# A graph network on one core: which operand of the weighted products is stationary

### What does this kernel compute?

```python
# layer 1
msg = xw[src_f] * norm[:, None]
out = jax.ops.segment_sum(msg, dst_f, num_segments=N) + b
return jnp.tanh(out)
# layer 3
msgs = edge_val[:, None] * ego_embed[edge_src]
neighbor_embed = jax.ops.segment_sum(msgs, edge_dst, num_segments=n)
add_embed = jax.nn.leaky_relu((ego_embed + neighbor_embed) @ W_gc.T + b_gc)
wise_embed = jax.nn.leaky_relu(ego_embed * neighbor_embed @ W_bi.T + b_bi)
```

### Which lines change?

The block of weights becomes the stationary side (128x128) and the features the moving one (128x64). All 98 products of a target tile add into one 128x64 result, by nodes. `sum_pair`, its matrix `fold` and its semaphores go; VectorE copies 128x64 instead of 128x128, and the tail reads the copy `sm` instead of PSUM.

```diff
             def take_sums(n, par, multiplied, times):
                 dve.wait_ge(multiplied, times)
-                nc.vector.tensor_copy(msum[:, par, :], M[par][:, 0:P]).then_inc(L[n].taken, 1)
+                nc.vector.tensor_copy(sm[:, par, :], M[par][:, 0:D]).then_inc(L[n].taken, 1)
...
-            def sum_pair(n, q):
-                pe.wait_ge(L[n].taken, q * 2 + (2 + n * T))
-                if n == GCN:
-                    pe.wait_ge(L[n].source, q + (PAIRS - 1))
-                else:
-                    pe.wait_ge(L[n].v0, q + BI * PAIRS)
-                for t in (0, 1):
-                    summed = nc.tensor.matmul(E1[:, t * D:(t + 1) * D], msum[:, t, :], fold[:, :], start=True, stop=True)
-                summed.then_inc(L[n].summed, 1)
-
...
             def weigh_hi(par, tile, source, hi):
-                side = D * (hi % 2)
-                return nc.tensor.matmul(M[par][side:side + D, 0:P], source[:, hi, :], tile,
-                                        start=(hi < 2), stop=(hi >= T - 2))
+                return nc.tensor.matmul(M[par][:, 0:D], tile, source[:, hi, :], start=(hi == 0), stop=(hi == T - 1))
...
-                    summed = E1[:, 0:2 * D].rearrange("p (t c) -> p t c", c=D)
-                    dve.wait_ge(L[BI].summed, q1)
-                    nc.vector.tensor_tensor(cat[:, :, 0:D], own(X, q), summed, ALU.add).then_inc(L[BI].both, 1)
-                    nc.vector.tensor_tensor(cat[:, :, D:2 * D], own(X, q), summed, ALU.mult).then_inc(L[BI].both, 1)
+                    dve.wait_ge(L[BI].taken, q * 2 + (2 + BI * T))
+                    nc.vector.tensor_tensor(cat[:, :, 0:D], own(X, q), sm[:, :, :], ALU.add).then_inc(L[BI].both, 1)
+                    nc.vector.tensor_tensor(cat[:, :, D:2 * D], own(X, q), sm[:, :, :], ALU.mult).then_inc(L[BI].both, 1)
...
-                            pieces = [add_up, turn, mix]
+                            pieces = [turn, mix]
```

More of the change, by code:

```diff
@@ L174, in dense @@
         ones = sb("ones", [P, 1])
-        fold = sb("fold", [P, D])
         w0_raw = sb("w0_raw", [D, 2, D])
@@ L212, in dense @@
         xt = sb("xt", [D, 2 * P])
-        msum = sb("msum", [P, 2, P])
         th = sb("th", [P, 2, D])
@@ L238, in dense @@
         c_w0 = sem("c_w0")
-        c_fold = sem("c_fold")
         c_x = sem("c_x")
@@ L338, in __init__ @@
                 if n == GCN:
-                    self.summed = sem("summed")
                     self.lo_hot = sem("lo_hot")
@@ L350, in __init__ @@
                     self.both = sem("both")
-                    self.summed = sem("summed_last")
         L = []
@@ L478, in _ @@
         def _(pool):
-            for signal in (L[GCN].summed, L[GCN].source, L[GCN].tanh, L[GCN].plane1, L[GCN].left1, L[GCN].plane2,
+            for signal in (L[GCN].source, L[GCN].tanh, L[GCN].plane1, L[GCN].left1, L[GCN].plane2,
                            L[GCN].left2, L[GCN].plane3):
                 pool.sem_inc(signal, PAIRS)
-            for signal in (L[BI].v3, L[BI].turned, L[BI].feats, L[BI].mixed, L[BI].summed, L[BI].both):
+            for signal in (L[BI].v3, L[BI].turned, L[BI].feats, L[BI].mixed, L[BI].both):
                 pool.sem_inc(signal, 3 * PAIRS)
@@ L647, in _ @@
             dve.wait_ge(c_ident, 14)
-            nc.vector.tensor_tensor(fold[:, :], ident[:, 0:D], ident[:, D:2 * D], ALU.add).then_inc(c_fold, 1)
             dve.wait_ge(c_w0in, 16 * 3)
@@ L944, in gcn_gap @@
                                 dve.wait_ge(L[n].xn, q + n * PAIRS)
-                                dve.wait_ge(L[n].summed, q1)
+                                dve.wait_ge(L[n].taken, q * 2 + (2 + n * T))
                                 nc.vector.scalar_tensor_tensor(
-                                    v[:, :, :], own(XS, q), FILL, E1[:, 0:2 * D].rearrange("p (t c) -> p t c", c=D),
+                                    v[:, :, :], own(XS, q), FILL, sm[:, :, :],
                                     ALU.mult, ALU.add).then_inc(L[n].v0, 1)
@@ L1065, in _ @@
             pe.wait_ge(c_ident, 14)
-            pe.wait_ge(c_fold, 1)
             pe.wait_ge(p_hot, 2)
@@ L1205, in step_of @@
                         if n == GCN:
-                            if u == 13 and 0 in pairs:
-                                sum_pair(n, pairs[0][0])
                             if u == 14 and 2 in pairs:
@@ L1212, in step_of @@
                                 q, q1 = pairs[3]
-                                if st.within(0, T + 4):
-                                    pe.wait_ge(L[n].v0, q + (2 + n * PAIRS))
                                 mix_pair(n, q1, w2_sb[:, :])
@@ L1246, in step_of @@
                             q1 = held(pe, q + 1 + n * PAIRS)
-                            def add_up():
-                                sum_pair(n, q)
                             def turn():
@@ L1267, in step_of @@
                                 product = product_of(st, tile, hi)
-                                if hi in (20, 48, 76) and pieces:
+                                if hi in (48, 76) and pieces:
                                     pieces.pop(0)()
```

### What did one profiled run look like?

One profiled execution on the slowest core, in us unless ns is written; L12 is line 12 of the kernel. 1 busy time (PEld: TensorE's weight loads), 2 busy tenths in 40 slices (PEclk: granted clock), 3 DMA queues, 4 the chain that ended last, 5 costly groups with the idle time before them and its releaser, 6 DMA issues.

```text
span 7319.4 us, 244005 instructions
## 1 busy us (share of the span) xinstructions
PE 6226.8 (85%) x109827; PEld 5366.7 (73%) x109827; DVE 3518.0 (48%) x6114; ACT 2842.5 (39%) x3811; POOL 121.0 (2%) x121
## 2 busy tenths in 40 slices
PE   4488898889888888888888888888999888888887
PEld 3366666666677777777777777777999877777777
DVE  5755555555576666666676666661111111111111
ACT  1477777777644444444454445450000000000000
POOL 3300000000000000000000000000000000000000
PEclk6699999999999999999999999998999999999999
DMA  6544444444455555555555555559999899999998
GB/s 138 202 199 182 199 190 190 182 199 186 177 233 216 225 216 216 220 229 211 219 230 229 225 216 233 222 218 381 399 398 397 368 424 422 421 425 418 419 420 368
DMA packets 219259, 1987.45 MB, mean 272 GB/s; under 512 B 91219, under 2 KB 138227, under 8 KB 142931
## 3 DMA queue, kind: packets, MB, share of 16 engines
q1 hardware_dynamic: 168432, 1946.27, 64.2%
q0 software_dynamic: 6272, 19.27, 0.9%
q10 hardware_dynamic: 43619, 6.77, 0.6%
HBM read 1004.06 MB, written 978.09 MB: 271 GB/s over the span
## 4 chain that ended last, share of the span: by engine, by line
PE 74%; DMA 12%; issue 8%; ACT 3%; DVE 2%; ACTq 1%; SPq 0%; DVEq 0%
PE main L1150 28%; PE main L1146 24%; PE form L1168 19%; DMA big<-weights 11%; ACT big L584 2%; PE mixed_ps L1142 1%; PE turned_ps L1123 1%; PE mixed_ps L1131 1%; PE form L1090 1%; ACT hot L549 0%; DVE hot L878 0%; PE form L1083 0%; DMA planes_d<-plane_st 0%; DMA big<-counts 0%; DVE big L717 0%
## 5 line engine op out<-in xcount | busy, mean ns | idle before, releaser
L584 ACT ACTIVATE big<-form 128x784 bf16<-128x784 f32 (+1 forms) x3136 | 2546.6, 823 | 1907.2 <-PE form L1168 1761.3
L1168 PE MATMUL form<-hot 64*128 64x98 bf16 x50176 | 1722.4, 208 | 508.5 <-issue 370.7
L1168 PEld LDWEIGHTS form<-hot 64*128 64x128 bf16 x50176 | 1254.3, 96 | 1007.2 <-issue 633.6
L1150 PE MATMUL main<-big,XS 128*64 128x128 f32 x19208 | 1559.9, 287 | 91.6 <-issue 91.4
L1146 PE MATMUL main<-big 128*128 128x192 bf16 x16072 | 1592.0, 249 | 22.9 <-DMA big<-counts 21.7
L875 DVE TENSOR_TENSOR hot<-iota_bf,code_tile 128x1568 bf16<-128x1568 bf16 x784 | 764.0, 975 | 1657.4 <-PE form L1168 1652.8
L1150 PE MATMUL main<-big,X 128*64 128x128 f32 x19208 | 1179.6, 283 | 252.3 <-DMA big<-weights 152.5
L1146 PEld LDWEIGHTS main<-big 128*128 128x128 bf16 x16072 | 1274.6, 99 | 139.2 <-issue 22.8
L1150 PEld LDWEIGHTS main<-big,XS 128*64 128x64 f32 x19208 | 1209.1, 141 | 216.4 <-issue 103.4
L1150 PEld LDWEIGHTS main<-big,X 128*64 128x64 f32 x19208 | 1115.1, 142 | 297.2 <-issue 147.3
L887 DVE TENSOR_TENSOR hot<-hot,code_tile 128x1568 bf16<-128x1568 bf16 x1176 | 1099.6, 967 | 0.0
(11 more groups left out here) (143 smaller groups left out, 1751.8 us busy)
## 6 DMA issues: line engine op xcount, KB each, us to landing
weights<-big SPq DMA_DIRECT2D x98, 6272.0 KB, 18.2
big<-weights SPq DMA_DIRECT2D x196, 3136.0 KB, 23.6
counts<-big SPq DMA_DIRECT2D x98, 3136.0 KB, 10.8
big<-counts SPq DMA_DIRECT2D x132, 1568.0 KB, 8.5
hot<-counts SPq DMA_DIRECT2D x64, 1568.0 KB, 8.3
codes<-hot SPq DMA_DIRECT2D x7, 2240.0 KB, 9.4
code_tile<-codes SPq DMA_DIRECT2D x98, 160.0 KB, 2.2
code_tile<-codes SPq DMA_DIRECT2D x98, 64.0 KB, 2.2
```

Source lines behind the costliest of these rows:

```text
L584: nc.scalar.activation(A[st.j % 2][:, :, u * UNIT:(u + 1) * UNIT].rearrange("p t (c e) -> p t c e", e=2), F[u % 2][:, :, :].rearrange("p e ...
L1150: return nc.tensor.matmul(M[par][side:side + D, 0:P], source[:, hi, :], tile, start=(hi < 2), stop=(hi >= T - 2))
L1168: formed = nc.tensor.matmul(F[u % 2][:, e, c * P:c * P + T], one_lo[par][rows, col, :], marks[rows, col, :], start=(k == 0), stop=(n == ED ...
```

### How long did it take before?

| what | value |
|---|---|
| median of 3 runs | 7309.69 us (7306.48 to 7319.13) |
| profiled execution | 7321.15 us, span 7319.4 us |
| PE busy | 6226.8 us (85%) |
| DVE busy | 3518.0 us (48%) |
| ACT busy | 2842.5 us (39%) |
| L1150, XS (GCN): PE busy, instructions | 1559.9 us, 19208 |
| L1150, X (BI): PE busy, instructions | 1179.6 us, 19208 |
| L1150, X (BI): idle before, of which DMA of the weights | 252.3 us, 152.5 us |
| chain of waits: L1150, L1146, L1168, DMA of the weights | 28%, 24%, 19%, 11% |

### Faster or slower?

Run time went up by 57.0%.

The kernel after took 11475.55 us (median of 3 runs, 11430.73 to 11544.82) against 7309.69 us: 1.570 times as long, 95% interval 1.560 to 1.580. The profiled execution has a span of 11428.9 us, 4110 us more than before.

A forecast was written before the change was run, and what follows sets the result against it. TensorE was taken to bound the second layer, and to replace the loads as the limit of the last. 7310 us before, +880 for the second layer and +650 for the last, gave 8840 us, range 8680 to 8990.

The forecast's parts named there:

- The load paces the pass, from 57 to 106 ns: Weighted products of the second and last layers: the stationary side's load, now 128x128, sets a pass's time, 57 to 106 ns.
- The shorter moving side gives nothing back: Same products: cutting the moving side from 128 to 64 columns saves no time, since the load sets the pace.
- In the last layer TensorE becomes the limit, with some gaps and lowered clock, which was 0.94 before, +650 us: Last layer: 21.5 us of TensorE work a strip exceeds 15.3 us of loads; 2110 us against 1500, +650 with gaps and clock.
- Second layer: +940 us for the passes, -29 for the small sums, -30 for gaps, +880 us: Second layer: 19,208 passes 49 ns dearer, +940 us; 49 small sums gone, -29; issue gaps shrinking, -30; together +880.
- The stated way to be faster, a wide load hidden behind the moving columns: Second and last layers: pass stays near 57 ns, only the second layer's small sums go, 7280 us; chance of faster 0.04.

### Why was the prediction wrong?

The prediction had the direction and the price of a pass, and missed the size: 8840 us (8680 to 8990) against 11475.55. The main cause of the measured outcome is in two parts. The larger is TensorE's clock. Gaps in the engine's work, though not every one, lower it from 1.00 to 0.50 (2.4 to 1.2 GHz), and a product with a 128-column float32 load and 64 moving columns does not bring it back: the granted clock was 0.50 through the whole last layer, 0.94 before. With the moving side doubled to 128 columns, the loads left as they were, the kernel took 8744.72 us, the clock 0.99 in that layer. By the spans (11429, 8743 and 7319 us), some 2686 of the 4110 us are the clock, and 1424 us are the smaller part, the dearer pass at nearly full clock (1.71 us for fourteen against 1.02). The line between them is blurred by an estimated 70 us, as the doubled moving side made fourteen passes of the second layer take 1.76 us instead of 1.71.

**"The load paces the pass, from 57 to 106 ns": right.** With the load narrowed to 64 columns in 96 of 98 products, which leaves out most of the sums of half the nodes, and the moving side left at 64, the kernel was back at 7316.29 us. At full clock a pass of the changed kernel costs 111.5 ns in a long row, so the term was 5% small. The Trainium skill states in "TensorE: Matmul & The Clock Gate", section "LDWEIGHTS (loading the stationary operand)", that a load takes its columns divided by 1.2 in ns whatever the rows, an estimated 107 ns for 128 columns. The trace is near that at full clock, with 111.5 ns a pass; at half clock a pass took twice as long, 213 ns.

**"The shorter moving side gives nothing back": half right.** At full clock it gives next to no time back (111.5 ns a pass in a long row with 64 moving columns, 111.7 with 128), but with it the clock no longer came back after a gap. The sum treated moving columns as worthless once the load was longer; the doubled moving side made the kernel 2731 us faster at an unchanged number of passes.

**"In the last layer TensorE becomes the limit, with some gaps and lowered clock, which was 0.94 before, +650 us": the step that failed.** That TensorE becomes the limit was right: the DMA share fell from 0.99 to 0.38. But the clock of before was carried over to other work. The layer took 4198 us instead of 1522, +2676; with the clock kept by the wide moving side it took 2240, +718, so the difference of 1958 us is the clock: 19,600 passes and 101 ns more for each at half clock would be 1980 us, an estimate. The start of the layer tells the two kernels apart: both idled some 10 us waiting for the first strip, and then the kernel before had 0.91 in its next 10 us, the changed one 0.50 for all its 4184 busy us. The Trainium skill, in the section "What's actually happening" of "TensorE: Matmul & The Clock Gate", gives full clock as the state of a busy engine and half clock as that of an idle one. This trace differs: TensorE counts as busy 4184 of 4198 us and stays at half clock, and the measurement decides.

**"Second layer: +940 us for the passes, -29 for the small sums, -30 for gaps, +880 us": too small.** What precedes the last layer grew by 1434 us, at a mean clock of 0.83 against 0.93; as in the last layer, the clock of before was assumed to stay. With the doubled moving side it grew by 706: less than 880, as idle time before the forming products went from 508 to 391 us, that before the weighted ones from 92 to 8 us, and the clock rose to 0.95. The engine's gaps, some 200 us less, gave back more than the 30 us allowed for them. The premise that this layer ran without a gap did not hold: TensorE was busy 160.73 of 183 us there in the kernel before.

**The stated way to be faster, a wide load hidden behind the moving columns: did not occur**, as the narrowed load shows: fourteen passes of the second layer took 0.97 us with it and 1.71 without.

What the old design had, and the prediction did not say, is where its 57 ns came from. With its even and odd products put into the same half of the array, and the small sum passing 64 rows instead of 128, that kernel took 8661.28 us: each pass then costs what the changed kernel's does at full clock (56 of them take 6.26 us in the last layer, 111.8 ns each). The Trainium skill, in "TensorEngine Tiling (Array Packing)", section "Key Properties", says that tiles of the array load and multiply independently of each other, and the trace agrees: fourteen passes take 1.02 us in two halves and 1.68 in one.

### What carries over to other kernels?

Price a float32 pass by the wider of its two sides, the load of the stationary side or the moving side, and count what runs beside it in the other half of the array: here a pass took 61 ns with both sides at 64 columns and 111.5 to 111.8 ns with either or both at 128 (the narrow loads all in one half of the array), while fourteen passes over two halves of the array took 1.02 us and fourteen wide ones 1.71. Then ask what the new pattern does to the clock after each gap, and look at the granted clock of the work itself, not at busy time. Where a load is wider than its moving side, moving columns that nobody needs can be worth having: here they cost some 70 us by estimate and saved 2731 us in all.

### What did the runs show of the hardware that was not expected?

- Work that keeps TensorE busy need not raise its clock: 4184 busy us of 4198 at 0.50, while the same loads with twice the moving columns ran at 0.99.
- The same work kept a clock of 1.00 for some 134 us after other work had raised it, and lost it at a gap of 1.63 us. A gap of 2.10 us in the work with 128 moving columns left a dip to 0.83 over 10 us and 1.00 behind it, and eleven of fourteen such gaps left no dip; one of 2.16 us was among these, so the length of a gap alone did not decide.
- At half clock there was next to no idle time for want of instructions in the last layer (0.2 us in the rows of its products, against 99.4 before); at full clock with 128 moving columns fourteen gaps of 1.6 to 2.2 us came, once in six tiles.
